# A LoRA layer and a top-2 mixture of experts: identity folded into the first layer's weights, its output split straight from PSUM

## The edit

In the first layer the identity is added to the transposed base weights (`wT` becomes W plus ident), so that PSUM holds x1 but for the bias. x1's high part is taken from PSUM by ACT (bias added there), its low part from PSUM by DVE, and the full x1 is put together later by POOL as high plus low. Of the four scaled copies of B, the last two are made on POOL in buffers of their own. On ACT the gelu table is loaded before the second `copy_xT`, and the cast of the shared up weights is done ahead of the third. On DVE the router's last five small steps come after `w_eff(0)`. PE's read of the singles' experts (`downs_of(0)`) moves from inside the last shared chunk to after `gate_up_single(0)`, and ACT's cast of slot 0's down weights moves ahead of slot 0's first gelu.

```diff
-        with nc.sbuf_tensor("sB", [P, 2, GB, H], F32) as sB:
+        with nc.sbuf_tensor("sB", [P, NG, GB, H], F32) as sB:
@@ GpSimd
+            pool.wait_ge(setup_sb, 2)
+            for g in range(2, NG):
+                pool.tensor_tensor(sB[:, g, :, :],
+                                   bT[:, :].rearrange("p (a o) -> p a o", a=1).to_broadcast([P, GB, H]),
+                                   lora_s[:, g * GB:(g + 1) * GB].rearrange("p (b a) -> p b a", a=1)
+                                   .to_broadcast([P, GB, H]), ALU.mult).then_inc(sB_later, 1)
...
-            def x1_split(g):
-                if g >= 2:
-                    pool.wait_ge(x1_ready, g + 1)
-                    pool.tensor_copy(x1_hi(g), xn[:, g * GB:(g + 1) * GB, :]).then_inc(x1hi_ready, 1)
-                pool.wait_ge(x1hi_ready, g + 1)
-                pool.tensor_tensor(x1_lo(g), xn[:, g * GB:(g + 1) * GB, :], f32(x1_hi(g)),
-                                   ALU.subtract).then_inc(x1lo_later, 1)
+            def x1_whole(g):
+
+                pool.wait_ge(x1lo_ready, g + 1)
+                pool.tensor_tensor(total[:, g * GB:(g + 1) * GB, :], f32(x1_hi(g)), f32(x1_lo(g)), ALU.add
+                                   ).then_inc(x1_ready, 1)
...
-            x1_split(1)
-            pool.wait_ge(x1_ready, NG)
+            x1_whole(0)
+            pool.wait_ge(x1_ps, NG)
             pool.memset(base[:, :, :], 0.0).then_inc(base_zero, 1)
...
-            x1_split(2)
+            x1_whole(1)
             up_lo(0, 1)
-            x1_split(3)
             up_lo(1, 2)
...
+            x1_whole(2)
             up_lo(2, 4)
             up_lo(3, 5)
+            x1_whole(3)
             up_lo(4, 5)
@@ ScalarE
             def split_x1_hi(g):
-                act.wait_ge(x1_ready, g + 1)
-                act.copy(x1_hi(g), xn[:, g * GB:(g + 1) * GB, :]).then_inc(x1hi_ready, 1)
+                act.wait_ge(x1_ps, g + 1)
+                act.activation(x1_hi(g), bank[4 + g][:, :].rearrange("p (b s) -> p b s", b=GB), ACT.Identity,
+                               bias=bias[:, 0:1]).then_inc(x1hi_ready, 1)
...
             copy_xT(0)
+            act.wait_ge(exp_done, 1)
+            act.activation(rt[:, 24:25], rt[:, 8:9], ACT.Gelu_apprx_tanh).then_inc(gelu_table, 1)
             copy_xT(1)
 
             act.wait_ge(ld_sh_gate, 16)
             act.copy(wsh[:, 0:I], raw_sh[:, 0, :]).then_inc(sh_hi, 1)
-            copy_xT(2)
-            split_x1_hi(0)
-
             act.wait_ge(ld_sh_up, 16)
             act.copy(wsh[:, 2 * I:3 * I], raw_sh[:, 1, :]).then_inc(sh_hi, 1)
+            copy_xT(2)
+            act.wait_ge(ld_bias, 16)
+            split_x1_hi(0)
             copy_xT(3)
             split_x1_hi(1)
-
-            act.activation(rt[:, 24:25], rt[:, 8:9], ACT.Gelu_apprx_tanh).then_inc(gelu_table, 1)
+            split_x1_hi(2)
+            split_x1_hi(3)
...
-                    if n == 0:
+                    if n == 0 and not (isinstance(p, int) and p == 0):
                         down_hi(p, j, down_at(act, 2 * p))
...
             act.wait_ge(lists_ready, 2)
+            down_hi(0, 0, down_at(act, 0))
             for p in range(NBUF):
                 slot(p, p)
@@ VectorE
-            def first_layer(g):
-
-                dve.wait_ge(x1_ps, g + 1)
-                dve.wait_ge(xT_ready, g + 1)
-                dve.scalar_tensor_tensor(xn[:, g * GB:(g + 1) * GB, :],
-                                         bank[4 + g][:, :].rearrange("p (b s) -> p b s", b=GB), bias[:, 0:1],
-                                         xT[:, g * GB:(g + 1) * GB, :], ALU.add, ALU.add).then_inc(x1_ready, 1)
+            def split_x1_lo(g):
+                dve.wait_ge(x1hi_ready, g + 1)
+                dve.scalar_tensor_tensor(x1_lo(g), bank[4 + g][:, :].rearrange("p (b s) -> p b s", b=GB), bias[:, 0:1],
+                                         f32(x1_hi(g)), ALU.add, ALU.subtract).then_inc(x1lo_ready, 1)
...
             scale_B(1)
+            router_weights()
             dve.wait_ge(setup_ps, 3)
-            dve.tensor_copy(wT[:, :], bank[6][:, 0:H]).then_inc(setup_sb, 1)
-            router_weights()
+
+            dve.wait_ge(consts, 1)
+            dve.tensor_tensor(wT[:, :], bank[6][:, 0:H], ident[:, :], ALU.add).then_inc(setup_sb, 1)
             dve.wait_ge(setup_sb, 3)
             w_eff(0)
-            scale_B(2)
+            router_sum()
             w_eff(1)
-            scale_B(3)
-            dve.wait_ge(ld_bias, 16)
-            first_layer(0)
             w_eff(2)
-
-            dve.wait_ge(x1hi_ready, 1)
-            dve.tensor_tensor(x1_lo(0), xn[:, 0:GB, :], f32(x1_hi(0)), ALU.subtract).then_inc(x1lo_first, 1)
-            first_layer(1)
-            w_eff(3)
-
             dve.wait_ge(sh_hi, 2)
             dve.tensor_tensor(wsh[:, 3 * I:4 * I], raw_sh[:, 1, :], f32(wsh[:, 2 * I:3 * I]),
                               ALU.subtract).then_inc(sh_lo, 1)
-            first_layer(2)
-            first_layer(3)
+            dve.wait_ge(ld_bias, 16)
+            split_x1_lo(0)
+            w_eff(3)
+            for g in range(1, NG):
+                split_x1_lo(g)
@@ TensorE
-                    if NC * g + c == NU - 1:
-                        pe.wait_ge(packs, P_FOUR_E)
-                        first.extend(downs_of(0))
...
             gate_up_single(0)
+            pe.wait_ge(packs, P_FOUR_E)
+            first = downs_of(0)
             down_shared(NG - 1, NC - 2)
             down_shared(NG - 1, NC - 1)
             gate_up_single(1)
```

More of the change, by code:

```diff
@@ L166, in lora_then_top2_moe @@
         sB_ready = sem("sB_ready")
+        sB_later = sem("sB_later")
         xT_ps = sem("xT_ps")
@@ L173, in lora_then_top2_moe @@
         x1hi_ready = sem("x1hi_ready")
-        x1lo_first = sem("x1lo_first")
-        x1lo_later = sem("x1lo_later")
+        x1lo_ready = sem("x1lo_ready")
         sh_hi = sem("sh_hi")
@@ L480, in _ @@
             pool.wait_ge(lists_ready, 2)
-            pool.wait_ge(x1lo_first, 1)
-            pool.wait_ge(x1lo_later, NG - 1)
+            pool.wait_ge(x1lo_ready, NG)
             for s in range(NBUF):
@@ L639, in router_weights, with router_sum @@
                 dve.tensor_scalar(rt[:, 16:18], rt[:, 8:10], rt[:, 2:3], None, ALU.mult).then_inc(rt_step, 1)
+            def router_sum():
                 dve.wait_ge(rt_step, 6)
@@ L652, in scale_B @@
             def scale_B(g, bT=bT):
-                if g >= 2:
-                    dve.wait_ge(delta_ps, g - 1)
-                dve.tensor_tensor(sB[:, g % 2, :, :],
+                dve.tensor_tensor(sB[:, g, :, :],
                                   bT[:, :].rearrange("p (a o) -> p a o", a=1).to_broadcast([P, GB, H]),
@@ L739, in sum_group @@
                 dve.wait_ge(down_done, NC * g + NC)
+                dve.wait_ge(x1_ready, g + 1)
                 x1 = total[:, bass.ds(g * GB, GB), :]
@@ L907, in delta_w @@
             def delta_w(g):
-                pe.wait_ge(sB_ready, g + 1)
-                pe.matmul(bank[g][:, :], a_sb[:, :], sB[:, g % 2, :, :].rearrange("p b o -> p (b o)"),
+                if g < 2:
+                    pe.wait_ge(sB_ready, g + 1)
+                else:
+                    pe.wait_ge(sB_later, g - 1)
+                pe.matmul(bank[g][:, :], a_sb[:, :], sB[:, g, :, :].rearrange("p b o -> p (b o)"),
                           start=True, stop=True).then_inc(delta_ps, 1)
@@ L931, in sort_starts @@
                 pe.wait_ge(sort_step, S_PAR)
-                pe.wait_ge(x1_ready, NG)
+                pe.wait_ge(x1lo_ready, NG)
                 pe.matmul(start_ps[0:B, 0:24], half[:, :], upick[:, :, :].rearrange("p a e -> p (a e)"),
@@ L979, in gate_up_shared @@
                     elif first == U_HI and t == 2:
-                        pe.wait_ge(x1_ready, 1)
+                        pe.wait_ge(x1lo_ready, 1)
                     elif first == U_HI:
@@ L994, in down_shared @@
                     if isinstance(g, int) and g == 0:
-                        pe.wait_ge(x1_ready, 2)
+                        pe.wait_ge(x1lo_ready, 2)
                         pe.wait_ge(sh_dlo, 1)
@@ L1004, in down_shared @@
                           ).then_inc(down_done, 1)
-            first = []
             def downs_of(k):
@@ L1123, in _ @@
             pe.wait_ge(sh_lo, 1)
-            pe.wait_ge(x1lo_first, 1)
+            pe.wait_ge(x1lo_ready, 1)
             shared_group(0)
-            pe.wait_ge(x1lo_later, 1)
+            pe.wait_ge(x1lo_ready, 2)
             shared_group(1)
             for g in range(2, NG):
-                pe.wait_ge(x1lo_later, g)
+                pe.wait_ge(x1lo_ready, g + 1)
                 shared_group(g)
```

## The computation

```python
# x (16, 128, 128), cond (16, 8); 8 experts
out  = einsum('btc,oc->bto', x, W_base) + b_base
h    = einsum('btc,erc->bter', x, As)
lora = einsum('bter,eor,be->bto', h, Bs, cond)
x1   = x + out + lora * 2.0                       # first layer, with residual
# second layer: the two experts with the highest softmax(cond), weights w (16, 8)
mlp(x, g, u, d) = (gelu(x @ g) * (x @ u)) @ d      # 128 -> 512 -> 128
result = x1 + sum_e w[:, e] * mlp(x1, gate[e], up[e], down[e]) + mlp(x1, shared...)
```

## Where the time went without the edit

| | before |
|---|---|
| median of 3 runs | 133.23 us (133.16 to 133.29) |
| profiled execution, its time | 133.25 us |
| its span | 131.6 us |
| PE busy | 125.8 us (96%) |
| DVE busy | 89.9 us (68%) |
| ACT busy | 70.5 us (54%) |
| POOL busy | 59.4 us (45%) |
| granted clock of PE | 1.0 |

### Its profile

The page is one execution under the profiler, slowest core; times in us unless marked ns, Lnnn a source line. Parts: engine busy times, 40 slices in busy tenths (PEclk is TensorE's granted clock), DMA queues, the critical chain, the costliest instruction groups (busy, mean ns, idle before and its releaser), DMA issues.

```text
span 131.6 us, 3151 instructions
## 1 busy us (share of the span) xinstructions
PE 125.8 (96%) x869; PEld 113.9 (87%) x869; DVE 89.9 (68%) x180; ACT 70.5 (54%) x134; POOL 59.4 (45%) x110
## 2 busy tenths in 40 slices
PE   6999999999999997999989999999999999999991
PEld 6657787878887867999989999999999999999991
DVE  2678879679977888643375677666867686766741
ACT  3431867977856874411284665666566755711110
POOL 5209285497785737352065325633463504610000
PEclk9999999999999999999999999999999999999999
DMA  3997888799100077469835875577599970013921
GB/s 55 278 332 271 229 264 237 237 293 298 47 2 0 0 216 252 143 248 404 344 120 199 319 279 204 202 281 299 199 308 328 396 224 0 2 29 136 272 70 56
DMA packets 14524, 26.56 MB, mean 202 GB/s; under 512 B 2224, under 2 KB 7600, under 8 KB 12976
## 3 DMA queue, kind: packets, MB, share of 16 engines
q1 hardware_dynamic: 14192, 26.35, 60.1%
q10 hardware_dynamic: 320, 0.07, 0.2%
HBM read 12.52 MB, written 1.31 MB: 105 GB/s over the span
## 4 chain that ended last, share of the span: by engine, by line
PE 86%; DVE 4%; issue 4%; DMA 1%; ACT 1%; DVEq 1%; POOL 1%; ACTq 0%; POOLq 0%
PE bank L1043 11%; PE bank L1081 8%; PE bank L1079 8%; PE bank L1080 8%; PE bank L1061 6%; PE bank L985 5%; PE bank L987 5%; PE bank L986 5%; PE bank L1101 5%; PE bank L1103 4%; PE bank L1102 4%; PE bank L1001 3%; PE bank L910 3%; PE bank L1003 3%; PE bank L1002 3%
## 5 line engine op out<-in xcount | busy, mean ns | idle before, releaser
L548 ACT ACTIVATE work<-bank 128x512 f32<-128x512 f32 x48 | 28.7, 598 | 40.2 <-PE bank L1081 18.3
L712 DVE TENSOR_TENSOR bank<-bank,work 128x512 f32<-128x512 f32 x40 | 27.9, 698 | 20.7 <-PE bank L1081 12.2
L477 POOL TENSOR_TENSOR wstd<-wexd,wstd 128x512 fp32r<-128x512 f32 x12 | 15.5, 1295 | 28.2 <-ACT wstd L590 28.2
L729 DVE TENSOR_TENSOR hT_lo<-bank,hT_hi 128x512 fp32r<-128x512 f32 x40 | 27.3, 682 | 1.3 <-issue 0.5
L1079 PE MATMUL bank<-xp,wst 128*128 128x256 f32 x96 | 27.2, 284 | 0.0
L1080 PE MATMUL bank<-xp,wst 128*128 128x256 f32 x96 | 27.2, 283 | 0.0
L1081 PE MATMUL bank<-xp,wst 128*128 128x256 f32 x96 | 27.2, 283 | 0.0
L557 ACT CAST hT_hi<-bank 128x512 fp32r<-128x512 f32 x40 | 23.3, 582 | 2.7 <-PE bank L1003 1.5
L1080 PEld LDWEIGHTS bank<-xp,wst 128*128 128x128 f32 x96 | 18.4, 192 | 0.0
L1079 PEld LDWEIGHTS bank<-xp,wst 128*128 128x128 f32 x96 | 18.4, 192 | 0.0
L1081 PEld LDWEIGHTS bank<-xp,wst 128*128 128x128 f32 x96 | 18.4, 192 | 0.0
(11 more groups left out here) (154 smaller groups left out, 213.9 us busy)
## 6 DMA issues: line engine op xcount, KB each, us to landing
wst<-wex SPq DMA_DIRECT2D x12, 1024.0 KB, 4.9
raw_ex<-n_L_cond_skill_gate_dram SPq DMA_DIRECT2D x8, 256.0 KB, 3.4
raw_ex<-in_L_cond_skill_up_dram SPq DMA_DIRECT2D x8, 256.0 KB, 4.2
sst<-n_L_cond_skill_gate_dram SPq DMA_DIRECT2D x8, 256.0 KB, 3.2
sst<-in_L_cond_skill_up_dram SPq DMA_DIRECT2D x8, 256.0 KB, 4.1
xn<-in_x_dram SPq DMA_DIRECT2D x4, 256.0 KB, 4.2
out_dram<-xT SPq DMA_DIRECT2D x4, 256.0 KB, 2.7
sst<-_L_cond_shared_gate_dram SPq DMA_DIRECT2D x1, 256.0 KB, 4.0
```

The costliest lines, as they stand in the source:

```text
L548: act.activation(gelu_sb[q], gate_ps[q][:, :], ACT.Gelu_apprx_tanh).then_inc(gelu_done, 1)
L712: dve.tensor_tensor(up_ps[u][:, :], up_ps[u][:, :], gelu_sb[q], ALU.mult).then_inc(h_done, 1)
L729: dve.tensor_tensor(hT_lo[:, q, :], up_ps[u][:, :], f32(hT_hi[:, q, :]), ALU.subtract).then_inc(lo_done, 1)
```

## Timing with the edit

Faster: a run takes 1.4% less time than it did.

The kernel after took 131.13 us (median of 4 runs, 130.28 to 131.94) against 133.22 us before: a ratio of 0.9855, with a 95% interval of 0.9818 to 0.9892. In a second session, on a chip with other kernels beside it, it took 131.60 us (6 runs, 131.16 to 131.97), a ratio of 0.9870 (0.9841 to 0.9900). The four runs of before that stood beside the first result lay within 0.13 us of each other; but 17 more of it beside the experiments lay between 132.44 and 134.02 us on one chip and 17 between 132.75 and 134.00 on another, so that a spread of over a microsecond is not the new kernel's alone.

The account below looks back on a forecast made before the run. TensorE was taken to bound the kernel (125.8 of 131.6 us busy), so only holes in its stream could be won: 0.3 us front, 0.95 us read, about 0.45 us slot 0, sum 1.7 us, giving 131.5 us, range 130.9 to 132.3.

Parts of the forecast that it names:

- The read: End of the shared expert: PE's register read, moved behind the first single's sixteen matmuls, should be hidden, winning 0.95 us.
- The cast of slot 0's down weights: Slot 0: ScalarE's cast, moved into its idle 3.33 us, costs nothing, and about 0.45 us comes back.
- The front: End of the first layer: VectorE makes the last group's weights sooner, so that group starts near 15.4, not 15.69; 0.3 us.
- GpSimd's full x1 delays the singles' inputs, within their slack: Inputs of the singles: GpSimd putting x1 together delays them by some 1.3 us, within their slack.
- The three terms: The forecast gains: 0.3 us at the front, 0.95 us for PE's register read, about 0.45 us in slot 0.
- The other side: Identity activation from PSUM reloads a table twice (1.28 us each), read stays exposed: about 134.0 us; chance of slower 0.03.

## Review

### Why the prediction was right, and where its steps were not

**The outcome.** 131.5 us was forecast, with a range of 130.9 to 132.3; 131.13 and 131.60 us were measured. The main cause is the move of PE's register read: with that move alone the kernel took 132.11 us against 133.09. The move of ScalarE's cast adds to it: with both moves, and the front as it was, 131.54 us against 133.17. That is 1.6 us, most of the 2.1 us of the first measurement and all of the 1.5 us of the second. The front's part alone, without the two moves, took 134.10 us, longer than before. The sum of 1.7 us holds 0.3 us for the front, which no run shows as a gain in time clear of the noise; that the two measured medians stand on either side of 131.5 is in part luck.

**The read (forecast 0.95 us, measured 1.0 us in time and 1.1 in the trace): right.** It stood where PE had nothing queued, right behind a word that VectorE had only just packed, and cost 0.82 us from 49.17 to 50.00. Behind the sixteen matmuls of the first single, with the read alone moved, the next matmuls follow at once (49.48 plus 1.78 is 51.26). From the first shared matmul to the first single it took 34.11 us before and 32.99 with the read alone moved.

**The cast of slot 0's down weights (forecast 0.45 us, measured 0.4 to 0.6): right.** With it moved, the stretch from the first to the fifth single took 63.09 to 63.13 us in four profiles; with it in place 63.47 to 63.63 in four.

**The front (forecast 0.3 us): the gain is there, its size hangs on a moment that the forecast took as fixed, and it is given back.** In every trace PE starts at half rate, at 1.2 GHz by the durations, and goes on at 2.4: a 128x512 product takes 1.71 us and later 0.86 us, and only in one of the eight profiles did the first product, with 1.57 us, hold the step. The granted clock reads 1.00 in both stretches; the durations alone show the step. Worked out from the first product or transposes with a duration in between, it fell at 7.6, 9.2 and 10.2 us in the three profiles with the old front, and the first shared matmul then came at 16.49, 16.71 and 16.84. With the new front it fell at 8.0, 8.05, 9.3, 10.4 and 11.1, and that matmul came at 15.80, 15.78, 16.23, 16.77 and 17.11. So at a late step the new front is worth 0.1 to 0.2 us, at 9.2 about 0.5, and at an early one 0.7. The old front had PE wait for VectorE when the rate rose early (1.1 us in one profile, 0.4 in another) and so ended between 16.49 and 16.84 in all three. The new one follows the step. That this is why its times spread over 1.7 us is not shown, as those of the kernel before spread over 1.6 us on one chip. The forecast also had VectorE take the last weights as soon as PE had delivered them, and PE go straight on. PE did go straight on where the step came late. With the early step PE had delivered at 13.18, VectorE took it only at 13.91, and PE's last sixteen matmuls of the first layer took 2.34 us instead of 2.06. What PE ran before the step is the same in all: the same warm-up, transposes and first product. The Trainium skill, in TensorE: Matmul & The Clock Gate, under "What's actually happening", has the moment depend on where a free-running monitor stands when the first matmul lands, and vary by half a microsecond either way; the traces agree that the kernel does not set it (8.05 and 9.3 us in two profiles of the same kernel), but show 3.5 us between the earliest and the latest, and here the measurement decides.

**"GpSimd's full x1 delays the singles' inputs, within their slack": the step that failed.** The delay of the inputs was within the slack, but the additions also hold up VectorE. In the kernel after this is seen where both engines begin almost at once. VectorE's timeline:

```profile
38.32 1.78 DVE L736 TENSOR_TENSOR wex<-raw_ex,wex 128x512 fp32r<-128x512 f32 x1
```

GpSimd's timeline:

```profile
38.28 1.27 POOL L383 TENSOR_TENSOR xn<-x1s 128x512 f32<-128x512 f32 x1
```

The subtraction takes 0.68 us by itself; it ended at 40.10, GpSimd's addition at 39.55. It began 0.04 us behind the addition and ended 0.55 us behind it. VectorE works in order, so the shared sum and the packed words behind it can come later: in that profile PE lost nothing by it, but in a second one of the same kernel, with one such subtraction of 1.57 us and a packing step of 1.18, the stretch from the first shared matmul to the first single took 33.80 us instead of 32.97. With the front's part alone, cutting two of these additions to one column each brought the time from 134.10 to 132.91 us. The Trainium skill says the same in SBUF — State Buffer, under "Who interferes with whom": a VectorE instruction with two inputs in SBUF contends with a GpSimd instruction that reads SBUF, only one of them can hold the shared ports, and the order of issue decides which is blocked. The trace agrees: of 0.68 us of its own the subtraction had 0.55 left when the addition ended, and the same 0.55 in the subtraction of 1.57 us in the second profile (42.36 behind 41.81).

It happens at the front as well, to the subtraction ahead of the last group's weights (line 702), which was in the chain of the kernel after with 0.97 us. There GpSimd's part is a subtraction that stood in the kernel before too. VectorE's and then GpSimd's timeline there:

```profile
11.64 1.69 DVE L702 TENSOR_TENSOR wsh<-sst,wsh 128x512 fp32r<-128x512 f32 x1
```

```profile
11.51 1.27 POOL L378 TENSOR_TENSOR wshd<-raw_shd,wshd 128x512 fp32r<-128x512 f32 x1
```

In the profiled execution of the kernel before, the longest of its eight gate subtractions took 0.99 us. The old front is not free of such meetings either: in the profile with the read alone moved, where PE came to its full rate earliest, two of its VectorE instructions took 1.53 and 1.49 us instead of 0.7.

**The three terms are not a sum.** With the new front, the read's old place costs more than with the old one: 133.28 us with the read put back against 131.60, 1.7 us, because the packed word comes later there (33.15 us behind the first shared matmul in its profile, 32.18 in the kernel before). The read's new place covers what the collisions do to that word. Counting the front on top of the two moves gives 131.54 without it and 131.13 and 131.60 with it. The intervals overlap (0.9882, 0.9852 to 0.9912, against 0.9855 and 0.9870), so whether the front brings anything in the end stays open. The profile behind the first result, at 130.70 us, had the early step and no wait on a collision; at 131.97 us the second had a later step and a wait of 0.55 us. That the executions without a profile differ for the same two reasons is argued from these, not shown.

**The other side.** The strongest way to a slower kernel was named as another table for ScalarE's identity from PSUM, loaded twice at 1.28 us, with the read exposed as well, for about 134.0 us. The price does not add up: 131.5 plus 2.56 plus 0.95 is 135.0. It did not come about: there was no load between the identity and the gelu, and the first gelu began at 16.54, right behind the last of the four splits.

### What to carry to other kernels

In this kernel a register read on PE's queue cost 0.8 us where nothing was queued ahead of it, and nothing behind sixteen matmuls that did not need it; there a late producer of the word was covered too. Look for such a block to put the read behind. Work moved to GpSimd is not free for VectorE just because another engine does it: look for VectorE instructions with both inputs in SBUF that will run beside it, and for what stands behind them in order. And when one front waits on VectorE and the other on PE, compare them at an equal moment of PE's full rate, over several profiles, before a term is booked to the change.

### What was not expected of the hardware

- Tiny VectorE instructions are held up too: a packing step on one partition with 16 elements took 1.20 and 1.18 us beside a GpSimd addition in two profiles, and 0.29 us in the kernel before.
- It goes both ways, by the profile, whose GpSimd times are rough. In the kernel with the read put back, GpSimd's addition began at 39.62, 0.01 us before VectorE's subtraction at 39.63 that took its normal 0.68 us, and took 1.82 us instead of 1.27; in the second profile of the kernel after both began at 38.75, with the same 0.68 and 1.82 us:

```profile
39.62 1.82 POOL L383 TENSOR_TENSOR xn<-x1s 128x512 f32<-128x512 f32 x1
```

- PE's step from half to full rate fell anywhere from 7.6 to 11.1 us over eight profiles, and the granted clock in the records did not show it (1.00 before and after it).
